# A complex matrix product from three real products instead of four, in a linear-attention layer

## The edit

With A = W_real and B = W_imag (transposed), the FFN is computed as K1 = (x_real + x_imag) A, out_real = K1 - x_imag (A + B), out_imag = K1 + x_real (B - A). Per chunk GpSimd first makes `xs_fm` = x_real + x_imag; TensorE makes K1 in a bank of its own with 4 matmuls, between the first V half and the state update; ScalarE copies K1 to `k1_sb`; GpSimd, after the addition of the bias, adds it to both halves of `x_res`. Each output half then has 4 + 8 matmuls. The order on GpSimd is turned: the work on `x_res`, then `xs_fm`, then the copy of the state. `m_sb` holds A, -(A + B) and B - A, so VectorE now waits for GpSimd's part of each block of rows, and GpSimd from the third block on for VectorE's.

```diff
-        m_sb = sb("m_sb", [128, 8, 1024], BF16)
+        m_sb = sb("m_sb", [128, 3, 4, 512], BF16)
+        xs_fm = [sb(f"xs_fm{i}", [128, 4, 128], BF16) for i in range(2)]
+        k1_sb = sb("k1_sb", [128, 512], F32)
...
-            for unit in (("qk", M, s4), ("qk", M, s4 + 1), ("v", c + 1, 0), ("qk", M, s4 + 2),
-                         ("qk", M, s4 + 3), ("v", c + 1, 1), ("out", c - 2, 0), ("out", c - 2, 1)):
+            for unit in (("qk", M, s4), ("qk", M, s4 + 1), ("v", c + 1, 0), ("k1", c - 1, 0),
+                         ("qk", M, s4 + 2), ("qk", M, s4 + 3), ("v", c + 1, 1), ("out", c - 2, 0), ("out", c - 2, 1)):
...
 # GpSimd, building m_sb
                 for p0 in range(4):
+                    acc = m_re[p0 % 2]
+                    if p0 >= 2:
+                        gp.wait_ge(dve_m, 9 * (p0 - 1))
...
-                    gp.tensor_copy(m_sb[:, 4 + p0, 512:1024], m_sb[:, p0, 0:512]).then_inc(pool_m, 1)
+                    gp.tensor_copy(m_sb[:, 0, p0, :], acc).then_inc(pool_m, 1)
...
 # GpSimd, slot c
                 for c in SLOTS:
+                    b = c - 2
+                    if 0 <= b < NCH:
+                        gp.wait_ge(xres_in[b % 4], 16 * (b // 4 + 1))
+                        gp.tensor_tensor(x_res[b % 4][:, :], x_res[b % 4][:, :], bias[:, :],
+                                         ALU.add).then_inc(pool_b, 1)
+                        gp.wait_ge(pool_b, b + 1)
+                        gp.wait_ge(act_k1, b + 1)
+                        both = x_res[b % 4][:, :].rearrange("p (a o) -> p a o", a=2)
+                        gp.tensor_tensor(both, both,
+                                         k1_sb[:, :].rearrange("p (a o) -> p a o", a=1).broadcast_to((128, 2, 512)),
+                                         ALU.add).then_inc(pool_xb, 1)
+                    if 0 <= c < NCH:
+                        m, cm = c // MC, c % MC
+                        gp.wait_ge(xnT_in[c % 2], 16 * (c // 2 + 1))
+                        await_(gp, pe_k1, c - 1)
+                        gp.tensor_tensor(xs_fm[c % 2][:, :, :], xn_fm[m % 3][:, 0:4, 128 * cm:128 * (cm + 1)],
+                                         xn_fm[m % 3][:, 4:8, 128 * cm:128 * (cm + 1)], ALU.add).then_inc(pool_xs, 1)
                     b = c - 1
                     if 0 <= b < NCH and not last(b):
                         gp.wait_ge(dve_s, n_s(b))
                         gp.tensor_copy(s_bf[b % 2][:, :, 0:65], s_f32[:, :, 0:65]).then_inc(pool_s, 1)
-                    b = c - 2
-                    if 0 <= b < NCH:
-                        gp.wait_ge(xres_in[b % 4], 16 * (b // 4 + 1))
-                        gp.tensor_tensor(x_res[b % 4][:, :], x_res[b % 4][:, :], bias[:, :],
-                                         ALU.add).then_inc(pool_xb, 1)
...
 # TensorE
+                def k1(b):
+                    g = bank["k1", b, 0]
+                    if b == 0:
+                        pe.wait_ge(pool_m, POOL_M)
+                    pe.wait_ge(pool_xs, b + 1)
+                    await_bank(g)
+                    for kc in range(4):
+                        mm = pe.matmul(bG[g][:, :], xs_fm[b % 2][:, kc, :], m_sb[:, 0, kc, :],
+                                       start=(kc == 0), stop=(kc == 3))
+                    mm.then_inc(pe_k1, 1)
+                    free[g] = (act_k1, b + 1)
...
-                    for kc in range(8):
-                        pe.matmul(bG[g][:, :], xn_fm[m % 3][:, kc, 128 * cm:128 * (cm + 1)],
-                                  m_sb[:, kc, 512 * half:512 * (half + 1)], start=(kc == 0), stop=False)
+                    for kc in range(4):
+                        pe.matmul(bG[g][:, :], xn_fm[m % 3][:, 4 * (1 - half) + kc, 128 * cm:128 * (cm + 1)],
+                                  m_sb[:, 1 + half, kc, :], start=(kc == 0), stop=False)
...
-                    if 0 <= c - 1 < NCH and not last(c - 1):
-                        s_update(c - 1)
+                    if 0 <= c - 1 < NCH:
+                        k1(c - 1)
+                        if not last(c - 1):
+                            s_update(c - 1)
...
 # ScalarE, between the first V copy and the third exponential of slot c
+                def k1_copy(b):
+                    act.wait_ge(pe_k1, b + 1)
+                    await_(act, pool_xb, b)
+                    act.copy(k1_sb[:, :], bG[bank["k1", b, 0]][:, :]).then_inc(act_k1, 1)
...
 # VectorE, building m_sb
-                    dve.tensor_scalar(m_sb[:, 4 + p0, 0:512], m_sb[:, p0, 512:1024], -1.0, None,
-                                      ALU.mult).then_inc(dve_m, 1)
-                    m_done[0] += 1
+                    dve.wait_ge(pool_m, 8 * p0 + 7)
+                    dve.scalar_tensor_tensor(m_sb[:, 1, p0, :], m_re[p0 % 2], -1.0, m_im,
+                                             ALU.mult, ALU.subtract).then_inc(dve_m, 1)
+                    dve.tensor_tensor(m_sb[:, 2, p0, :], m_im, m_re[p0 % 2], ALU.subtract).then_inc(dve_m, 1)
+                    m_done[0] += 2
```

More of the change, by code:

```diff
@@ L88, in build @@
         g1_sb = {"R": x_res[2][:, 0:512], "I": x_res[2][:, 512:1024]}
-        m_acc = {"R": x_res[1][:, 0:512], "I": x_res[1][:, 512:1024]}
+        m_re = [x_res[1][:, 0:512], x_res[0][:, 0:512]]
+        m_im = x_res[1][:, 512:1024]
         m_tmp = {"R": x_res[3][:, 0:512], "I": x_res[3][:, 512:1024]}
@@ L109, in build @@
         pe_v = sem("pe_v")
+        pe_k1 = sem("pe_k1")
         pe_sc = sem("pe_sc")
@@ L118, in build @@
         act_v = sem("act_v")
+        act_k1 = sem("act_k1")
         dve_init = sem("dve_init")
@@ L136, in build @@
         pool_s = sem("pool_s")
+        pool_xs = sem("pool_xs")
+        pool_b = sem("pool_b")
         pool_xb = sem("pool_xb")
@@ L165, in build @@
         POOL_M = 32
-        DVE_M = 32
+        DVE_M = 36
         with nc.Block() as block:
@@ L176, in _ @@
                     gp.memset(vb[:, :, 64:65], 1.0).then_inc(pool_init, 1)
+                gp.wait_ge(bias_in, 32)
+                gp.tensor_tensor(bias[:, :], bias[:, :], x_res[0][:, :], ALU.add).then_inc(pool_init, 1)
+                gp.wait_ge(pool_init, 4)
                 gp.wait_ge(g_in, 64)
@@ L184, in _ @@
                         b = g2_sb["R"][:, 16 * c:16 * (c + 1)]
-                        to = m_acc["R"] if c == 0 else m_tmp["R"]
+                        to = acc if c == 0 else m_tmp["R"]
                         await_(gp, pool_m, n)
@@ L193, in _ @@
                             gp.wait_ge(pool_m, n)
-                            to = m_sb[:, p0, 0:512] if c == 3 else m_acc["R"]
-                            gp.tensor_tensor(to, m_acc["R"], m_tmp["R"], ALU.add).then_inc(pool_m, 1)
+                            gp.tensor_tensor(acc, acc, m_tmp["R"], ALU.add).then_inc(pool_m, 1)
                             n += 1
                     gp.wait_ge(pool_m, n)
-                    gp.tensor_copy(m_sb[:, 4 + p0, 512:1024], m_sb[:, p0, 0:512]).then_inc(pool_m, 1)
+                    gp.tensor_copy(m_sb[:, 0, p0, :], acc).then_inc(pool_m, 1)
                     n += 1
[L201 to L204, removed]
                 for c in SLOTS:
+                    b = c - 2
[15 more added lines that the diff above has]
+                                         xn_fm[m % 3][:, 4:8, 128 * cm:128 * (cm + 1)], ALU.add).then_inc(pool_xs, 1)
                     b = c - 1
@@ L277, in _ @@
                         else:
-                            sp.wait_ge(pool_init, 4)
+                            sp.wait_ge(pool_m, POOL_M)
                             sp.wait_ge(dve_m, DVE_M)
@@ L470, in _ @@
                         v_copy(c + 1, 0)
+                    if 0 <= c - 1 < NCH:
+                        k1_copy(c - 1)
                     if M < NM:
@@ L561, in m_imag @@
                         b = g2_sb["I"][:, 16 * c:16 * (c + 1)]
-                        to = m_acc["I"] if c == 0 else m_tmp["I"]
+                        to = m_im if c == 0 else m_tmp["I"]
                         await_(dve, dve_m, m_done[0])
@@ L570, in m_imag @@
                             dve.wait_ge(dve_m, m_done[0])
-                            to = m_sb[:, p0, 512:1024] if c == 3 else m_acc["I"]
-                            dve.tensor_tensor(to, m_acc["I"], m_tmp["I"], ALU.add).then_inc(dve_m, 1)
+                            dve.tensor_tensor(m_im, m_im, m_tmp["I"], ALU.add).then_inc(dve_m, 1)
                             m_done[0] += 1
                     dve.wait_ge(dve_m, m_done[0])
-                    dve.tensor_scalar(m_sb[:, 4 + p0, 0:512], m_sb[:, p0, 512:1024], -1.0, None,
-                                      ALU.mult).then_inc(dve_m, 1)
-                    m_done[0] += 1
+                    dve.wait_ge(pool_m, 8 * p0 + 7)
[3 more added lines that the diff above has]
+                    m_done[0] += 2
                 dve.memset(epsc[:, :], EPS).then_inc(dve_init, 1)
```

## The computation

```python
xn = _layernorm(x)
# attention: 16 heads of 64
phi_q, phi_k = elu(xn @ Wq.T) + 1, elu(xn @ Wk.T) + 1;  v = xn @ Wv.T
S += phi_k[..., :, None] * v[..., None, :];  z += phi_k        # per token, in order
att = (phi_q @ S) / (sum(phi_q * z) + EPS)
# FFN: W_real, W_imag are 512 x 512, unfolded from two small tensors each
W = einsum('abcd,cefg->abefdg', G1, G2).reshape(512, 512)
x_real, x_imag = split(xn, 2, axis=-1)
out_real = x_real @ W_real.T - x_imag @ W_imag.T + bias_real
out_imag = x_real @ W_imag.T + x_imag @ W_real.T + bias_imag
y = x + att @ Wo.T + bo + concatenate([out_real, out_imag], axis=-1)
```

## Baseline

| | |
|---|---|
| time, median of 2 runs | 1374.18 us (1369.13 to 1379.23) |
| profiled execution, its own time | 1368.66 us |
| its span, slowest core | 1367.1 us (cores 1360.9 to 1367.1) |
| TensorE busy | 1262.0 us, 92% |
| VectorE busy | 866.9 us, 63% |
| ScalarE busy | 260.4 us, 19% |
| GpSimd busy | 238.0 us, 17% |

### Profiler output for the unedited kernel

One profiled execution on the slowest core, in us unless ns is written; L12 is line 12 of the kernel. 1 busy time (PEld: TensorE's weight loads), 2 busy tenths in 40 slices (PEclk: granted clock), 3 DMA queues, 4 the chain that ended last, 5 costly groups with the idle time before them and its releaser, 6 DMA issues.

```text
span 1367.1 us, 26583 instructions; the slowest of 8 cores (1360.9 to 1367.1 us)
## 1 busy us (share of the span) xinstructions
PE 1262.0 (92%) x9088; PEld 588.7 (43%) x9088; DVE 866.9 (63%) x1501; ACT 260.4 (19%) x513; POOL 238.0 (17%) x180
## 2 busy tenths in 40 slices
PE   0488999999999999999999999999999999999987
PEld 0133444444444444444444444444444444444433
DVE  2587666676666667666766666676666666655433
ACT  0122121222222212221222222122212112211100
POOL 8700111111020111101110111111011101111112
PEclk9979999999999999999999999999999999999999
DMA  9994445344445543543454354445534543332333
GB/s 206 193 148 96 113 132 136 98 118 135 113 110 130 135 109 107 135 132 92 128 136 116 107 129 136 103 113 135 129 94 131 135 118 73 100 88 81 71 99 106
DMA packets 262514, 162.85 MB, mean 119 GB/s; under 512 B 220912, under 2 KB 237296, under 8 KB 262384
## 3 DMA queue, kind: packets, MB, share of 16 engines
q1 hardware_dynamic: 245744, 152.76, 43.7%
q0 software_dynamic: 16640, 8.39, 5.1%
HBM read 85.56 MB, written 33.55 MB: 87 GB/s over the span
## 4 chain that ended last, share of the span: by engine, by line
PE 73%; DVE 13%; issue 7%; ACT 3%; DMA 2%; DVEq 1%; SPq 1%; ACTq 0%
PE bG L305 25%; PE bG L334 16%; PE bG L338 16%; PE bG L318 9%; DVE sc_sb L514 5%; DVE att_tok L530 3%; ACT esc L453 2%; PE bN L407 2%; DMA xn_fm<-xn_pre 2%; PE bN L375 2%; DVE esc L505 1%; PE bS L363 1%; PE bN L351 1%; DVE rec_t L526 1%; DVE x_res L564 1%
## 5 line engine op out<-in xcount | busy, mean ns | idle before, releaser
L305 PE MATMUL bG<-xn_fm,wt_Wk 128*128 128x512 bf16 x1024 | 244.8, 384 | 46.1 <-DMA xn_fm<-xn_pre 46.1
L505 DVE TENSOR_SCALAR esc<-esc 128x512 bf16<-128x512 bf16 x256 | 138.5, 541 | 221.4 <-ACT esc L453 221.4
L453 ACT ACTIVATE esc<-bG 128x512 bf16<-128x512 f32 x256 | 152.6, 597 | 654.9 <-PE bG L305 654.8
L305 PE MATMUL bG<-xn_fm,wt_Wq 128*128 128x512 bf16 x1024 | 249.2, 388 | 11.7 <-DVE phi_k L507 6.4
L318 PE MATMUL bG<-wt_Wv,xn_fm 128*128 128x512 bf16 x1024 | 247.5, 386 | 0.0
L334 PE MATMUL bG<-m_sb,xn_fm 128*128 128x512 bf16 x1024 | 243.7, 381 | 0.0
L338 PE MATMUL bG<-wt_Wo,att_fm 128*128 128x512 bf16 x1024 | 241.9, 379 | 0.0
L210 POOL CAST s_bf<-s_f 128x520 bf16<-128x520 f32 x60 | 37.1, 619 | 1096.2 <-DVE s_f L546 935.8
L552 DVE TENSOR_TENSOR x_res<-bG,x_res 128x512 f32<-128x512 f32 x128 | 88.5, 691 | 141.8 <-PE bG L338 141.2
L514 DVE TENSOR_TENSOR sc_sb<-bS,mask 128x1024 bf16<-128x1024 f32 x128 | 155.4, 1214 | 6.8 <-PE bN L375 6.3
L305 PEld LDWEIGHTS bG<-xn_fm,wt_Wk 128*128 128x128 bf16 x1024 | 94.7, 98 | 150.6 <-issue 51.2
(11 more groups left out here) (36 smaller groups left out, 558.0 us busy)
## 6 DMA issues: line engine op xcount, KB each, us to landing
x_ln<-x SPq DMA_DIRECT2D x64, 512.0 KB, 4.7
x_res<-x SPq DMA_DIRECT2D x64, 512.0 KB, 4.9
y<-x_res SPq DMA_DIRECT2D x64, 512.0 KB, 3.1
pk_tok<-phi_k SPq DMA_TRANSPOSE x512, 2.3
wt_Wk<-Wk POOLq DMA_DIRECT2D x4, 512.0 KB, 26.2
wt_Wq<-Wq POOLq DMA_DIRECT2D x4, 512.0 KB, 45.1
wt_Wv<-Wv POOLq DMA_DIRECT2D x4, 512.0 KB, 57.0
wt_Wo<-Wo POOLq DMA_DIRECT2D x4, 512.0 KB, 70.6
```

The lines of the kernel that those rows point to most:

```text
L305: mm = pe.matmul(bG[g][:, :], wt[w][:, kc, 128 * i:128 * (i + 1)], xn_fm[M % 3][:, kc, :], start=(kc == 0), stop=(kc == 7))
L453: act.activation(esc[t % 4][:, :], bG[bank["qk", M, u]][:, :], AF.Exp).then_inc(act_exp, 1)
L505: dve.tensor_scalar(e[:, :], e[:, :], 1.0, None, ALU.min).then_inc(dve_min, 1)
```

## A guess before measuring

The prediction took TensorE to bound the kernel where the change acts: 1374 - 61 - 20 + 15 = 1308 us, set at 1313 us since the fill may come out smaller, with 1294 to 1345 us as the range.

## Timing with the edit

The kernel now needs 5.9% less time.

The kernel became faster: 0.9409 of the time before, 95% interval 0.9356 to 0.9463. On the 1374.2 us of before that is 1293 us. The profiled execution took 1286.4 us, that of before 1368.7 us. The median of all executions is 1299.3 us, because in some of them part of the cores had a lower granted clock, 0.81 to 0.97 instead of 0.99; the ratio leaves out those that lost most by it.

What follows compares the result with a forecast made beforehand.

Steps and rivals of the forecast that it cites:

- direction: Whole kernel: faster by over 2% with chance 0.80, within 2% with 0.14, slower with 0.06.
- the main term: FFN matmuls on TensorE: 256 of 1024 go, at 0.238 us each, 61 us less.
- the fill of TensorE's wait: Ahead of the state update: four shared matmuls, 0.95 us, fill some 20 us of the 32.5 us wait for the division.
- meetings of GpSimd and VectorE: VectorE's `esc` minimum slowed by GpSimd additions: 1 to 2 us more per chunk, 10 us in all reaching TensorE.
- The start, 5 us lost: While the matrices are built: VectorE and GpSimd wait for each other, costing 5 us.
- the strongest rival: Four minima per chunk, 1.2 us longer each: 307 us on VectorE, a quarter reaching TensorE, 1390 us; no separate chance given.

## Looking back

### Why the prediction was right in direction and short in size

The main cause of the gain: TensorE bounds the kernel, and the change takes 256 of its matmuls away. With two matmuls per output half put back into the changed kernel, and nothing else altered, the median core took 1339.5 us instead of 1282.7 us, 57 us more. The second part is where the four matmuls of the shared product K1 stand, in TensorE's wait for the division: with them behind the state update instead of ahead of it the median core took 1310.9 us, 28 us more. Together these are 85 us; the whole change brought 81 us by the same measure (1363.5 to 1282.7 us).

The prediction forecast 1313 us, in a range whose lower end was 1294 us, and about 1293 us came. The direction and the main term were right. Two steps failed: the fill of TensorE's wait was counted at 20 us, and at 15 us in the forecast, where it is 28 us; and 10 us were added for meetings of GpSimd and VectorE (one slowing the other), of which nothing was found in the time. Term by term:

- **256 matmuls at 0.238 us, 61 us.** The mechanism was right and the size a little high. The 0.238 us came from a group's busy time divided by its count, and that counts the overlap with the next group. The starts of the groups give 0.216 us, 55 us in all, and putting the matmuls back cost 57 us. The Trainium skill, page "TensorE: Matmul & The Clock Gate", section "Back-to-back issue gap", gives for a lone matmul at full clock N / 2.4 + 2.5 ns, 215.8 ns for 512 columns: the trace's 215.6 ns agrees. The 131 ns that the same section gives for a stream of such matmuls with their weight loads is not what this trace shows.
- **The shared matmuls fill TensorE's wait for the division, 20 us.** The mechanism was right, and this term was the most mis-sized: it is 28 us, and the forecast of 1313 us took another 5 us off it, so that it stood 13 us short. By the prediction's own figures, four matmuls of 0.95 us stood ahead of waits of 0.57 us on average, 32.5 us in all; it counted 20 us and gave no reason for the rest. The wait rows also understate the wait, for the reason that the busy rows overstate the work: a group's end is drawn 0.165 us late. The row said 0.41 us where the starts show 0.58 us. The four matmuls, 0.86 us, brought that gap to 0.10 us: 0.48 us in each of 60 chunks with a state update, an estimated 29 us; with the four matmuls behind the update the gap was 0.58 us again and the kernel took 28 us more.
- **Meetings of GpSimd and VectorE, 10 us of which reach TensorE.** This step failed. The meetings came: VectorE's minimum into `esc` rose from 541 to 644 ns on average, 26 us in all, 0.4 us per chunk and not the 1 to 2 us expected. But behind the first slots none of it is seen to reach TensorE, which was busy for 1000.0 of 1000 us in the steady stretch (200 to 1200 us); and with the addition of K1 left out on GpSimd, VectorE's minimum took 31 us less on one core and the time was the same. VectorE had room for it: its busy share went from 63% to 70%. So the strongest rival fell too, by which the meetings would cost VectorE 307 us and a quarter of that would reach TensorE as waits for `phi`. The Trainium skill, "SBUF — State Buffer", section "Who interferes with whom", says that a `tensor_scalar` of VectorE can enter a mode that uses the ports shared with GpSimd, and that whichever of the two starts first then blocks the other until it is done. The 1.47 us for a minimum that takes 0.28 us alone, in the trace of before, agrees with it. But here a longer operation on VectorE was no loss, since that engine had slack.
- **The start, 5 us lost.** The sign was right, the size too small and the reason half wrong. The first output came 12.9 us later, the first state copy 9.3 us, and TensorE's waits for `phi` in the first slots rose by about as much, from 11.7 to 20.9 us. The prediction had the two engines waiting for each other. Giving GpSimd a buffer of its own for each block, so that it need not wait for VectorE, brought only 1.9 us. Of the rest, 5.9 us is VectorE's longer time on the matrices, 28.6 us instead of 22.7 us by its rows: two operations of 0.69 us instead of one of 0.29 us in each of four blocks, about 4.3 us, and longer operations where GpSimd works at the same time. The minimum too is longer where it meets GpSimd there, and which share the meetings have was not separated.

Against the 1313 us, two of the four terms thus erred to the cautious side, by 13 + 10 = 23 us, and the other two to the other side, by about 4 us and by 4 to 8 us; that part of the error cancelled was luck. The two measured parts, 85 us, less a late start of 9 to 13 us would give 72 to 76 us; the whole is 81 us. The traces place the remaining 5 to 9 us near the end. Behind the last copy of a fresh state, which opens the last of the four sequences, the slowest core took 297.8 us before the change and 266.2 us after, 31.6 us less. With the shared matmuls behind the update it took 7.9 us more there than the changed kernel, and with the 256 matmuls put back 17.6 us more, 25.5 us together. That leaves 6 us, of which matmuls at a lower clock, in the last section, are some; no run isolated them.

### What to carry to other kernels

Take the price of a matmul from the distance between the starts of back-to-back groups, and a wait on TensorE as the distance of starts less that price; busy time and listed waits each shift by the overlap of a group's end. When work on the bounding engine is rearranged, look for independent work that can stand just ahead of its most frequent wait: here 0.86 us of matmuls in front of a gap of 0.58 us was worth half as much as taking away 256 matmuls, a quarter of the FFN's. Work added to other engines was free here where TensorE showed no new wait, although it made a third engine's instructions longer; in the first slots, where TensorE did wait for VectorE, it was not.

### What the runs showed of the hardware that had not been expected

Near the end, where K and Q units are missing, waits of the kernel before were followed by a lower clock. The kernel before, TensorE at a state update there, with the wait ahead of it, the wait behind it and the V half that follows:

```profile
1284.61 0.44 PE L407 MATMUL bN<-v_sb,pk_tok 128*64 128x65 bf16 x16 [1.21 <-DVE att_tok L530]
1286.25 0.30 PE L351 MATMUL bN<-s_bf,phi_q 64*128 64x65 bf16 x8 [1.20 <-DVE s_f L546]
...
1287.41 3.16 PE L318 MATMUL bG<-wt_Wv,xn_fm 128*128 128x512 bf16 x8
```

Windows over the update with the wait behind it, and over the V half (after the length the busy us of TensorE, its weight loads, VectorE, ScalarE and GpSimd, then the granted clock, the DMA share and GB/s):

```profile
1284.60:1287.40 2.80, 1.59 (x40) 1.29 (x41) 0.70 (x1) 0.00 (x0) 1.27 (x2) 0.85 0.60 184
1287.40:1290.40 3.00, 3.00 (x12) 1.12 (x10) 2.19 (x4) 0.00 (x0) 1.65 (x1) 0.57 0.15 33
```

The same place in the kernel after, rows and windows:

```profile
1218.31 0.44 PE L444 MATMUL bN<-v_sb,pk_tok 128*64 128x65 bf16 x16 [0.34 <-DVE att_tok L576]
1219.96 0.30 PE L388 MATMUL bN<-s_bf,phi_q 64*128 64x65 bf16 x8 [1.20 <-DVE s_f L592]
...
1220.77 1.89 PE L341 MATMUL bG<-wt_Wv,xn_fm 128*128 128x512 bf16 x8
```

```profile
1218.30:1220.70 2.40, 1.19 (x38) 0.99 (x39) 0.70 (x1) 0.40 (x1) 0.62 (x1) 1.00 0.63 221
1220.70:1222.50 1.80, 1.80 (x17) 0.86 (x13) 1.35 (x3) 0.00 (x0) 1.23 (x1) 1.00 0.11 23
```

Before, TensorE waited 1.21 us ahead of the update and 1.20 us behind it, and then the granted clock of the V half was 0.57, near the lower of its two levels (1.2 GHz of 2.4): 3.16 us for 8 matmuls that take 1.89 us. After, the first wait was 0.34 us, the second 1.20 us, and the clock stayed at 1.00. In the steady stretch the clock is 1.00 in both kernels. This happened at three V halves of the kernel before (3.16, 3.49 and 3.46 us), some 4 us in all; after the change all three take 1.89 us. In the run with the shared matmuls behind the update the first wait was 1.21 to 1.35 us again and the second 0.23 to 0.31 us, and one of the three was slow (3.16 us). So with both waits long all three V halves were slow, with the first alone one of three, and with the second alone none. Why is not shown: no run changed these waits by themselves. After the last state update, behind a wait of 2.93 us before the change and of 2.07 us after it, the first matmuls were slow in both kernels.
